# First pairs of a fused audio tower: order of the first loads, engine of the squares, banks of the first queries

## What was changed

Loads: the input weights of layer 0 and the first half of pair 0's input are loaded first, each with a semaphore of its own; the second half and the weights of the other layers follow. Squares of pairs 0 and 1 are made by VectorE in place of GpSimd, at the head of steps 0, 3, 6 and 9. For pair 0 alone, queries 1, 3 and 5 go to the bank `pT1_ps`, and a query waits for the copy before the last one rather than the last; its norm transposes are issued in step 6 after mixer matmul 9, not in step 5, and query 0 in step 7.

```diff
--- before.py
+++ after.py
@@ -119,6 +119,11 @@
         step(t, t % LISTED, t // LISTED)
 
 
+def squared_by_dve(pair):
+
+    return isinstance(pair, int) and 0 <= pair < 2
+
+
 def has(tile):
     return not isinstance(tile, int) or 0 <= tile < TILES
 
@@ -270,6 +275,10 @@
 
             return pT0_ps if isinstance(a, int) and a < 2 and u % 2 else mix_ps
 
+        def query_bank(b, j):
+
+            return pT1_ps if isinstance(b, int) and b == 0 and j in (1, 3, 5) else b_ps
+
         def mix_free(a, u):
 
             return a * 16 + u - (1 if isinstance(a, int) and a < 2 and u > 0 else 0)
@@ -297,7 +306,7 @@
         xn2T_store = nc.dram_tensor("xn2T_store", (PAIRS * 128, COLS), F32, kind="Internal").ap()
 
         s = {n: sem(n) for n in (
-            "mixer_weights", "biases", "core_loaded", "attn_weights", "expert_weights", "shared_weights",
+            "first_weights", "first_half", "mixer_weights", "biases", "core_loaded", "attn_weights", "expert_weights", "shared_weights",
             "filled", "dummy_rows",
             "gp_const", "dve_const", "core_ready",
             "xin_loaded", "x_squared", "mix_mm", "mix_act", "z0_act", "squared", "z_added", "pooled_ok",
@@ -324,8 +333,10 @@
 
         @block.sync
         def _(sp):
-            sp.dma_start(w_in_sb[:, :, :], w_in).then_inc(s["mixer_weights"], 16)
-            sp.dma_start(xin[:, :, :], xT[:, 0:2 * FRAMES].rearrange("p (a n) -> p a n", a=2)).then_inc(s["xin_loaded"], 16)
+            sp.dma_start(w_in_sb[:, 0, :], w_in[:, 0, :]).then_inc(s["first_weights"], 16)
+            sp.dma_start(xin[:, 0, :], xT[:, 0:FRAMES]).then_inc(s["first_half"], 16)
+            sp.dma_start(xin[:, 1, :], xT[:, FRAMES:2 * FRAMES]).then_inc(s["xin_loaded"], 16)
+            sp.dma_start(w_in_sb[:, 1:LAYERS, :], w_in[:, 1:LAYERS, :]).then_inc(s["mixer_weights"], 16)
             sp.dma_start(q_sb[:, :, :], q_w).then_inc(s["attn_weights"], 16)
             sp.dma_start(v_sb[:, :], v_w).then_inc(s["attn_weights"], 16)
             sp.dma_start(gate_sb[:, :], gate_w).then_inc(s["attn_weights"], 16)
@@ -475,18 +486,20 @@
                 a, b, d, e = it + 2, it + 1, it - 1, it - 2
                 for n in range(STEPS):
                     i, m = divmod(n, 3)
-                    if runs(a) and m == 0:
+                    if runs(a) and m == 0 and not squared_by_dve(a):
                         square(a, i, 0)
                     if n == 3 and runs(b):
                         wait_apart(gp, s["mean1"], b * RT + RT, s["filled"])
                         gp.tensor_scalar(ve1[:, :], mv1[:, :, 1], EPS, None, ALU.add).then_inc(s["var1_eps"], 1)
                         wait(gp, s["var1_eps"], b + 1)
                         gp.tensor_tensor(rstd1[:, :], ve1[:, :], minus_half[:, :], ALU.pow).then_inc(s["rstd1_ok"], 1)
-                    if runs(a) and m == 0:
+                    if runs(a) and m == 0 and not squared_by_dve(a):
                         square(a, i, 1)
                     if runs(a) and n == 1:
                         wait(gp, s["xin_loaded"], a * 16 + 16)
                         wait(gp, s["z0_act"], a * 2)
+                        if isinstance(a, int) and a == 0:
+                            gp.wait_ge(s["first_half"], 16)
                         for h in range(2):
                             gp.tensor_tensor(x_sq[:, h, :], xin[:, h, :], xin[:, h, :], ALU.mult)\
                               .then_inc(s["x_squared"], 1)
@@ -729,6 +742,11 @@
                                   attn[:, :, :].rearrange("p (t h) v -> p t (h v)", t=RT),
                                   ALU.add).then_inc(s["h2_ok"], 1)
 
+            def square(a, i, h):
+
+                dve.wait_ge(s["mix_act"], a * 16 + 4 * i + h + 1)
+                dve.tensor_tensor(sq[i][:, h, :], xl[i][:, h, :], xl[i][:, h, :], ALU.mult).then_inc(s["squared"], 1)
+
             def pool(b, h):
 
                 wait(dve, s["z_added"], b * 8 + 6 + h + 1)
@@ -740,7 +758,7 @@
 
             def qx_copy(b, j, p):
                 wait(dve, s["qx_mm"], b * 8 + j + 1)
-                src = b_ps[:, 0:COLS].rearrange("p (b n) -> p b n", b=2)
+                src = query_bank(b, j)[:, 0:COLS].rearrange("p (b n) -> p b n", b=2)
                 dve.tensor_copy(qx[p][:, j // 2, :, HALF * (j % 2):HALF * (j % 2) + HALF], src).then_inc(s["qx_ok"], 1)
 
             def weighted_copy(g):
@@ -810,10 +828,13 @@
                                   y[:, 0:COLS].rearrange("p (t n) -> p t n", t=RT), ALU.add).then_inc(s["base_ok"], 1)
 
             def step(it, par):
-                b, c, d, e = it + 1, it, it - 1, it - 2
+                a, b, c, d, e = it + 2, it + 1, it, it - 1, it - 2
                 for n in range(STEPS):
                     hp, m = divmod(n, 3)
                     q, two = (d, 3) if hp == 0 else (c, hp - 1)
+                    if m == 0 and squared_by_dve(a):
+                        square(a, hp, 0)
+                        square(a, hp, 1)
                     if isinstance(it, int) and (it, n) in ADDED:
                         add_shared(ADDED.index((it, n)))
                     if m == 0 and runs(q):
@@ -967,7 +988,7 @@
 
         @block.tensor
         def _(pe):
-            pe.wait_ge(s["mixer_weights"], 16)
+            pe.wait_ge(s["first_weights"], 16)
 
             def mixer(a, u):
                 i, outer, h = u // 4, (u // 2) % 2, u % 2
@@ -978,8 +999,12 @@
                     wait(pe, s["squared"], a * 8 + 2 * i + h + 1)
                     w, rhs = w_out_c, sq[i]
                 else:
-                    if i == 0:
+                    if isinstance(a, int) and (a, u) == (0, 0):
+                        pe.wait_ge(s["first_half"], 16)
+                    elif i == 0:
                         wait(pe, s["xin_loaded"], a * 16 + 16)
+                    if isinstance(a, int) and (a, u) == (0, 4):
+                        pe.wait_ge(s["mixer_weights"], 16)
                     w, rhs = w_in_sb, (xin if i == 0 else xl[i - 1])
                 pe.matmul(mix_bank(a, u)[:, 0:FRAMES], w[:, i, :], rhs[:, h, :], start=True, stop=True)\
                   .then_inc(s["mix_mm"], 1)
@@ -1008,8 +1033,8 @@
                     if isinstance(b, int) and b == 0:
                         pe.wait_ge(s["attn_weights"], 48)
                 else:
-                    wait(pe, s["qx_ok"], b * 8 + j)
-                out = b_ps[:, 0:COLS].rearrange("p (b n) -> p b n", b=2)
+                    wait(pe, s["qx_ok"], b * 8 + j - (1 if isinstance(b, int) and b == 0 and j < 7 else 0))
+                out = query_bank(b, j)[:, 0:COLS].rearrange("p (b n) -> p b n", b=2)
                 left, main = (128, 0) if j % 2 == 0 else (0, 64)
                 pe.matmul(out[:, :, main:main + 128], q_sb[:, j, :],
                           xnT[p][:, :].rearrange("p (t n) -> p t n", t=RT)[:, 0::2, :], start=True, stop=True)
@@ -1166,16 +1191,20 @@
                     if n == 6 and runs(d):
                         wait(pe, s["next_ok"], d)
                         heads_T(d, 1)
+                    if n == 7 and isinstance(b, int) and b == 0:
+                        queries(b, 0, 1 - par)
                     if n >= 7 and runs(b):
                         queries(b, n - 6 + (n > 9), 1 - par)
                     if n == 9 and runs(c):
                         weighted(c, 0, par)
                     if m < 2 and runs(a):
                         mixer(a, 4 * hp + 1 + m)
-                    if n == 5 and runs(b):
+                    if runs(b) and n == (6 if isinstance(b, int) and b == 0 else 5):
                         normed_T(b)
-                    if n in (6, 9) and runs(b):
-                        queries(b, 0 if n == 6 else 4, 1 - par)
+                    if n == 6 and runs(b) and not (isinstance(b, int) and b == 0):
+                        queries(b, 0, 1 - par)
+                    if n == 9 and runs(b):
+                        queries(b, 4, 1 - par)
                     if m == 2 and runs(c):
                         main_T(c, hp, 0)
                     if m == 1 and runs(q):
```

## The program it belongs to

```python
def mixer(X):                                   # _L0_tok_ref
    z_list = [tanh(abs(core_diag[0]) * X * X)]
    for i in range(4):
        X = tanh(X @ W_in[i] + b_in[i])
        z = abs(core_diag[i + 1]) * X * X       # the squares
        z_list.append(tanh(z @ W_out[i] + b_out[i]))
    out = mean(z_list)
    return out.reshape(B, T // 2, 2, D).mean(axis=2)

h = mixer(x)
n = layernorm(h)
scores = einsum('bnd,hde,bme->bhnm', n, Q, n)   # n @ Q[h] are the queries
h = h + concat_heads(softmax(scores) @ n @ V)
h = h + experts(layernorm(h))                   # top 1 of 8, plus a shared one
```

## Baseline

| what | value |
|---|---|
| median of three runs | 1587.54 us (1586.79 to 1587.6) |
| profiled execution | 1586.84 us, span 1585.0 us |
| TensorE (PE) busy | 1552.4 us, 98% |
| VectorE (DVE) busy | 1036.9 us, 65% |
| ScalarE (ACT) busy | 933.1 us, 59% |
| GpSimd (POOL) busy | 874.8 us, 55% |
| PE busy in 15 to 20, 25 to 30, 30 to 35 us | 3.82, 2.85, 2.86 of 5 us |
| PE busy in 40 to 50, 50 to 60, 80 to 100 us | 8.64 and 9.61 of 10, 19.93 of 20 us |
| first matmul of pair 0, of pair 1, of pair 2 starts | 5.51, 25.57, 51.32 us |
| granted clock of TensorE in 35 to 40 us | 0.66; 1.00 in the stretches before and after |

### Profiler output for the unedited kernel

The page is one execution under the profiler, slowest core; times in us unless marked ns, Lnnn a source line. Parts: engine busy times, 40 slices in busy tenths (PEclk is TensorE's granted clock), DMA queues, the critical chain, the costliest instruction groups (busy, mean ns, idle before and its releaser), DMA issues.

```text
span 1585.0 us, 39726 instructions
## 1 busy us (share of the span) xinstructions
PE 1552.4 (98%) x11485; PEld 1290.5 (81%) x11486; DVE 1036.9 (65%) x2922; ACT 933.1 (59%) x2131; POOL 874.8 (55%) x1095
## 2 busy tenths in 40 slices
PE   6999999999999999999999999999999999999997
PEld 2688777788778788778788778888777889999997
DVE  2467777777777777777777777778421037777775
ACT  4566666666666666666666666665433345555553
POOL 6556666666666666566666566661220016666665
PEclk9999999999999999999999999999999999999999
DMA  3001001000000000100100100101274423333332
GB/s 125 11 20 36 26 26 34 26 26 30 33 25 29 30 25 30 34 25 25 35 25 30 34 25 25 35 17 52 86 219 135 117 67 47 49 47 48 48 47 28
DMA packets 88737, 72.40 MB, mean 46 GB/s; under 512 B 9888, under 2 KB 80096, under 8 KB 88544
## 3 DMA queue, kind: packets, MB, share of 16 engines
q1 hardware_dynamic: 70224, 58.30, 12.5%
q0 software_dynamic: 17872, 13.01, 5.7%
q10 hardware_dynamic: 576, 0.27, 0.1%
HBM read 39.60 MB, written 32.59 MB: 46 GB/s over the span
## 4 chain that ended last, share of the span: by engine, by line
PE 94%; DVE 2%; POOL 2%; issue 1%; ACT 1%; DMA 0%; POOLq 0%; SPq 0%; ACTq 0%; DVEq 0%
PE side_ps L984 21%; PE score_ps L1045 15%; PE side_ps L1014 7%; PE bank L1222 6%; PE score_ps L1222 6%; PE bank L1129 5%; PE bank L1064 5%; PE side_ps L1016 3%; PE bank L1077 3%; PE side_ps L1234 3%; PE bank L1234 3%; PE score_ps L1114 3%; PE side_ps L1114 3%; PE bank L1065 2%; PE bank L1081 2%; PE bank L989 2%
## 5 line engine op out<-in xcount | busy, mean ns | idle before, releaser
L472 POOL TENSOR_TENSOR sq<-xl 128x374 f32<-128x374 f32 x256 | 205.8, 808 | 226.8 <-ACT xl L576 226.0
L1045 PE MATMUL score_ps<-xnT,wide 128*128 128x187 f32 x1512 | 304.5, 324 | 0.0
L826 DVE TENSOR_REDUCE neg_max<-score_ps 128x2 f32<-128x374 f32 x378 | 205.1, 543 | 151.5 <-PE score_ps L1045 144.2
L1045 PEld LDWEIGHTS score_ps<-xnT,wide 128*128 128x128 f32 x1512 | 245.9, 190 | 38.6 <-issue 0.6
L984 PE MATMUL side_ps<-sq,w_out_c 128*128 128x374 f32 x496 | 206.0, 497 | 6.7 <-POOL sq L472 5.8
L744 DVE COPY wide<-side_ps 128x384 f32<-128x384 f32 x256 | 141.9, 554 | 107.0 <-PE side_ps L1016 100.5
L576 ACT ACTIVATE xl<-side_ps,b_in_sb 128x374 f32<-128x374 f32 x248 | 141.9, 572 | 118.6 <-PE side_ps L984 116.9
L512 POOL TENSOR_TENSOR z_sum<-z_sum,z 128x374 f32<-128x374 f32 x192 | 185.3, 977 | 41.6 <-ACT z L576 41.6
L576 ACT ACTIVATE z<-side_ps,b_out_sb 128x374 f32<-128x374 f32 x248 | 142.3, 574 | 99.8 <-PE side_ps L984 99.0
L548 POOL DMA_INDIRECT out_rows<-h_raw,tile_ids x76 | 118.2, 1556 | 79.0 <-DVE h_raw L958 66.0
L611 ACT ACTIVATE wide<-score_ps,neg_max 128x187 f32<-128x187 f32 x378 | 136.0, 413 | 42.6 <-DVE neg_max L826 42.6
(11 more groups left out here) (178 smaller groups left out, 3277.3 us busy)
## 6 DMA issues: line engine op xcount, KB each, us to landing
xin<-in_xT SPq DMA_DIRECT2D x32, 374.0 KB, 3.1
z<-sorted_rows SPq DMA_DIRECT2D x101, 66.0 KB, 1.8
h_store<-rows SPq DMA_DIRECT2D x32, 192.0 KB, 2.1
xn2T_store<-xn2T SPq DMA_DIRECT2D x32, 192.0 KB, 1.9
sq<-xn2T_store SPq DMA_DIRECT2D x32, 192.0 KB, 2.5
wide<-in_w SPq DMA_DIRECT2D x16, 256.0 KB, 3.4
w_sb<-in_w SPq DMA_DIRECT2D x1, 2048.0 KB, 9.2
sorted_rows<-rows,place_i POOLq DMA_INDIRECT x96, 2.3
```

The source lines that it names most:

```text
L472: gp.tensor_tensor(sq[i][:, h, :], xl[i][:, h, :], xl[i][:, h, :], ALU.mult).then_inc(s["squared"], 1)
L826: dve.tensor_reduce(neg_max[:, n % 4, :], scores_in(c, n), AX.X, ALU.max, negate=True)\
L1045: v = pe.matmul(out[:, t, :], q, xnT[p][:, half * HALF:half * HALF + TOK], start=True, stop=True)
```

## Forecast, written ahead of the run

TensorE, 98% busy and nearly full from 50 us, was taken to bound the kernel. Queries 2.5 us sooner plus two banks 1.2 gave 3.7 us; allowing a small part for contention and low clock, 1584.0 us, range 1581.0 to 1587.0.

## Timing with the edit

Change in run time: -0.28%.

| what | before | after |
|---|---|---|
| median | 1587.52 us (1586.65 to 1588.95, 19 runs) | 1582.55 us (1581.15 to 1586.02, 19 runs) |
| ratio of after to before | | 0.9972, 95% interval 0.9966 to 0.9978 |
| profiled execution, span | 1586.84, 1585.0 us | 1584.65, 1582.9 us |
| first matmul of pair 0, of pair 1, of pair 2 | 5.51, 25.57, 51.32 us | 4.90, 25.27, 49.86 us |
| first query of pair 0 | 40.04 us | 38.21 us |

By the ratio the kernel is 4.4 us faster, by the medians 5.0 us. The times of the new kernel spread over 4.9 us, those of the old over 2.3.

What follows compares the result with a forecast made beforehand.

Steps and rivals of the forecast that it cites:

- TensorE is full from iteration 0 on: Whole kernel: TensorE 98% busy, nearly full from 50 us; only iteration 0's start, at 51.32 us, can come forward.
- The earlier loads give 0.3 us: Start of kernel: TensorE starts earlier but then stands, as the first tanh at 7.42 waits for an unmoved bias; 0.3 us.
- A square costs 0.55 us on VectorE in place of 0.81: Pair 0's four layers: one square per layer on the chain, 0.25 us shorter, and no GpSimd queue; about 1.3 us.
- In iteration -1 the squares on VectorE remove a wait of 1.79 us: Iteration -1, matmul at 35.66: wait for a square goes; norm stays behind squares on VectorE; queries start some 2.5 us sooner.
- Two banks bring 1.2 us more: Pair 0's queries: four waits like the 0.65 us at 41.60 mostly go; tanh and square chain leaves perhaps 1.2 us.
- Contention could slow the squares: Squares on VectorE beside GpSimd's work: slowed like the xn operations, could cost 0.3 to 0.5 us per layer.
- the low clock could come back over the queries: TensorE's new stand before the norm transposes: low clock over the queries, four more matmul pairs at about 0.6 us extra.

## Looking back

### Why the prediction was right in its time and wrong in its main reason

The main cause of the measured gain, 4.4 to 5.0 us in one set of runs and 2.7 us by the medians of a second, is the second bank for pair 0's queries.

With the squares left on GpSimd and the rest of the change made, the kernel took 1583.51 us beside 1584.91 for the full change and 1587.57 for the kernel before; with the second bank taken away as well, it took 1586.56 beside 1587.71. The two ratios to the kernel before, 0.9980 (0.9971 to 0.9989) and 1.0000 (0.9991 to 1.0009), have intervals that just miss each other; leaving out the few runs at a lower mean clock, nine of each kernel, 1583.11 to 1584.38 and 1585.56 to 1586.79 us, lie wholly apart. With the squares on VectorE and the norm transposes left in step 5 it is 1585.32 us with two banks and the new loads, against 1591.35 with one bank and the old loads, and the traces give 5.20 us of that to the bank.

By the traces the later norm transposes brought 0.8 to 1.0 us and the loads 0.5 to 0.6 us. Squares on VectorE brought nothing measurable beside the other parts, and alone they made the kernel 3.6 us slower (1591.35 us, ratio 1.0024, interval 1.0014 to 1.0033).

- *TensorE is full from iteration 0 on, so the change can only bring its start forward, and the lead is kept to the end.* Right, to within about 1 us. Pair 2's first matmul came 1.46 us sooner, pair 4's 1.45 us, and the span was 2.1 us shorter. In the trace with squares on GpSimd pair 2 came 3.70 us sooner, and the span was 3.3 us shorter.
- *The earlier loads give 0.3 us, since the first tanh waits for a bias at 7.42 us.* Too small, and its reason fell. The first matmul moved from 5.51 to 4.90 us. The load of the bias is issued where it was, but landed 4.1 us after its issue in place of 5.2, and the first tanh came at 6.62 us, released by its matmul. Two pairs of traces that differ up to pair 1 by the loads alone put them at 0.53 us there with squares on GpSimd and at 0.63 us with squares on VectorE. The 0.30 us by which pair 1 began sooner in the full change (25.57 to 25.27) is loads and squares together, with the low clock until 14 us in place of about 12.4.
- *A square costs 0.55 us on VectorE in place of 0.81, 1.3 us over the four layers of pair 0.* The price was right for a square that ran apart from GpSimd's work, 0.55 us; the mean of the 16 was 0.685. But the 1.3 us did not arrive at pair 1. With the new loads and the low clock until 13.5 us or later, pair 1 began at 25.33 us with squares on GpSimd and at 25.27 with squares on VectorE; with squares on VectorE as the only change it began 0.40 us later than before. In the full change the first square took 1.20 us beside GpSimd's squares of the input. In one execution it took 0.55 us and the clock was up by 10 us; pair 1 then began at 23.33 us, 2.2 us sooner than before.
- *In iteration -1 the squares on VectorE remove a wait of 1.79 us and the half-speed matmuls behind it, and bring the queries 2.5 us forward.* This is the step that failed: the wait went, and the first query came only 1.83 us sooner (40.04 to 38.21), by another cause. The norm transposes don't need mixer matmul 7: they still waited for VectorE, whose norm now stood behind the squares. ScalarE had the norm's input ready 0.85 us sooner (its copy began at 31.02 us, before at 31.87), but the normalised values came no sooner (xn at 34.84 us, before 34.76). So the wait only moved to the transposes, where it is 1.96 us long, and 3.51 us with squares on VectorE alone. What brought the first query forward was mixer matmuls 8 and 9 done ahead of the transposes: with the transposes back in step 5 and all else changed, it came at 39.71 us. With squares on GpSimd they ran at full speed right behind the wait of 1.79 us, 0.79 and 0.90 us against 1.45 and 1.23 before, and the query came at 38.75 us; with squares on VectorE it came at 38.21, from 40.04.
- *Two banks bring 1.2 us more, held down by the tanh and square chain.* Undersized, and misread: it counted four waits of 0.65 us for a copy, and the trace before has two, at 41.60 and 48.23. With squares on GpSimd the stretch from the first query to pair 2 went from 11.29 to 8.87 us when the second bank was added, 2.42 us in the traces and about 3 us by the medians. With squares on VectorE that stretch is 11.65 us in the full change, against 11.28 before: the first queries run at half speed, and one waits 1.06 us for a copy that stands behind two squares. But there one bank would have cost far more, 15.51 us with squares on VectorE as the only change.
- *Contention could slow the squares, and the low clock could come back over the queries.* Both did. Two squares beside a GpSimd sum took 1.48 us in all, and single ones 1.14 and 1.20. The Trainium skill, page "SBUF — State Buffer", section "SBUF: two separate sides", says that VectorE and GpSimd share a port pair, which one of them holds for a whole instruction when the VectorE operation has two inputs in SBUF and the other reads there too. The traces agree: a square took 0.55 us apart from such work and up to 1.20 us beside it. Elsewhere GpSimd was the slower one: two squares at 44.42 and 45.70 us kept their 0.55 us, and the four sums beside them took 4.54 us in place of 3.79. The low clock lay over the first queries in both traces of the full change (0.78 and 0.79 granted in 35 to 40 us). With matmuls put into the wait it stayed at 1.00, the stretch from transposes to pair 2 took 1.44 us less, and the kernel took 1582.09 us, ratio 0.9966 (0.9954 to 0.9978). The prediction put the squares too high, the second bank too low and counted a small part of this cost, and so the errors met: 3.5 us forecast, 4.4 measured by the ratio. That the time came out near the forecast is luck.

Open: neither the loads nor the later transposes were run alone, so their sizes are read from traces. Open too is whether the clock alone makes the times of the changed kernel spread (1581.15 to 1586.78 us over all its runs). In its second set the mean granted clock was 0.998 in the two fastest executions and 0.995 in the three slowest, and the runs of 1591.2 us of the kernel with one bank had 0.993; but none of the changed kernel's fastest executions was profiled.

### What to carry to other kernels

A wait on an engine that works in a fixed order is worth its length only if nothing behind it waits for something later anyway; before pricing its removal, look for the next wait on the same path and who feeds it. Moving work from one engine to another puts it somewhere in the second engine's order, and what stands behind it there (here the norm and the copies that free a bank) can cost more than the faster operation saves: 0.26 us saved per square, 3.6 us lost when nothing else was changed. When parts of a change act on the same few microseconds, take them apart on the chip, since the sum may hide one part that only the others make harmless.

### What the runs showed of the hardware

- A wait of the same length had two sequels. After 1.79 us without a matmul the granted clock fell in the kernel before (0.66 in 35 to 40 us), but stayed at 1.00 in both kernels with squares on GpSimd and later transposes, where mixer matmuls 7, 8 and 9 and the transposes followed almost without a gap.
- The low clock at the start ends at different times in executions whose first 7 us are alike: by 10 us in one trace, near 14 us in three others of kernels with the new loads and squares on VectorE. They part at the first square, which took 0.55 us in the one and 1.15 to 1.21 us in the three, all beside the same work of GpSimd; TensorE then stood 0.25 us in the one and 0.85 to 0.91 in the three. Together that moved pair 1 by 1.9 us (23.33 and 25.27 us). Whether the shorter stand brought the clock up sooner is not shown.
- Small loads that were not touched landed sooner when a larger one was split and its bigger part issued later: the two biases, 2 KB each, came 3.9 to 4.4 us after their issue in six traces with the new loads and 5.2 to 5.4 us in two with the old.
- Extra matmuls whose output nobody uses made the kernel no slower where TensorE stood anyway, and shortened the stretch behind them by 1.44 us.
